# Router products moved into the norm, one-hot and permutation operands swapped, and a later scatter, in a four-layer kernel

**Profiler page.** How to read it: one execution, slowest core, us unless ns; L and a number is a source line. 1 busy time by engine, 2 the same in 40 slices (tenths; PEclk the granted TensorE clock), 3 DMA queues, 4 the chain that set the end, 5 groups by cost and what they waited for, 6 DMA issues and landing times. The chain is left out here.

```text
span 2401.3 us, 32563 instructions
## 1 busy us (share of the span) xinstructions
PE 1935.0 (81%) x11854; PEld 1202.7 (50%) x11921; DVE 1382.9 (58%) x1997; ACT 901.6 (38%) x1675; POOL 1026.5 (43%) x692
## 2 busy tenths in 40 slices
PE   4788888867699898878883598778856999868799
PEld 2333333322227666647562266578752566527554
DVE  0489898997653378867452366533224566634134
ACT  1656564534221322233231333535444344453221
POOL 0658586863000088831765433157773011101420
PEclk9999999999896689986996799769988899975899
DMA  5334343441100000002242100211143466403111
GB/s 175 124 120 153 123 150 124 141 148 44 72 1 1 4 1 1 1 1 89 75 86 65 31 1 2 105 30 51 49 98 82 114 164 164 111 22 140 29 60 62
DMA packets 99577, 180.71 MB, mean 75 GB/s; under 512 B 18316, under 2 KB 65307, under 8 KB 95226
## 3 DMA queue, kind: packets, MB, share of 16 engines
q1 hardware_dynamic: 88861, 157.58, 20.5%
q0 software_dynamic: 10560, 21.04, 3.7%
HBM read 139.88 MB, written 38.90 MB: 74 GB/s over the span
## 5 line engine op out<-in xcount | busy, mean ns | idle before, releaser
L3121 POOL TENSOR_TENSOR ma_dbu<-ma_dtu,ma_bsb 128x1024 f32<-128x1024 f32 x128 | 301.1, 2359 | 115.7 <-DVE ma_state L3159 115.7
L3159 DVE TENSOR_TENSOR_SCAN ma_state<-ma_da_ps,ma_dbu 128x1024 f32<-128x1024 f32 x128 | 292.2, 2283 | 66.1 <-ACT ma_da_ps L2968 65.7
L2836 PE MATMUL ma_y_ps<-ma_hc,ident 128*128 128x512 f32 x512 | 246.1, 603 | 1.1 <-DVE ma_hc L3168 1.1
L2968 ACT ACTIVATE ma_da_ps<-ma_dt,ma_a 128x512 f32<-128x512 f32 x256 | 169.5, 685 | 165.7 <-DVE ma_state L3159 165.5
L1432 POOL TENSOR_TENSOR h_pr<-h_q,h_kd 128x1408 f32<-128x1408 f32 x32 | 86.8, 2715 | 295.7 <-ACT h_vd L1523 295.0
L3168 DVE TENSOR_TENSOR ma_hc<-ma_state,ma_c_ps 128x1024 f32<-128x1024 f32 x128 | 156.1, 1220 | 16.7 <-PE ma_c_ps L2821 11.4
L2836 PEld LDWEIGHTS ma_y_ps<-ma_hc,ident 128*128 128x128 f32 x512 | 98.5, 192 | 84.5 <-issue 64.2
L2578 DVE TENSOR_REDUCE L3a_neg<-L3a_mx_ps 128x4 f32<-128x512 f32 x128 | 88.0, 688 | 91.0 <-PE L3a_mx_ps L2409 90.7
L2821 PE MATMUL ma_c_ps<-ma_bc,ma_pick 96*128 96x512 bf16 x256 | 78.8, 390 | 74.8 <-DVE ma_hc L3168 74.7
L2542 ACT ACTIVATE L3a_p<-L3a_st_ps 128x512 f32<-128x512 f32 x128 | 76.1, 596 | 138.9 <-PE L3a_st_ps L2435 138.6
L1470 PE MATMUL h_sc_ps<-h_pr,ident 128*128 128x256 f32 x512 | 120.8, 391 | 0.0
(11 more groups left out here) (422 smaller groups left out, 4370.3 us busy)
## 6 DMA issues: line engine op xcount, KB each, us to landing
ma_bsb<-ma_b_rows SPq DMA_DIRECT2D x128, 512.0 KB, 3.6
m_w<-in_m_w SPq DMA_DIRECT2D x6, 2048.0 KB, 12.4
L3a_q<-L_q_parts SPq DMA_DIRECT2D x48, 192.0 KB
L3a_k<-L_k_parts SPq DMA_DIRECT2D x48, 192.0 KB
L_out<-L3a_o_sb SPq DMA_DIRECT2D x32, 256.0 KB, 3.6
slots_sent<-r_rows SPq DMA_DIRECT2D x24, 256.0 KB, 2.6
slots_back<-m_out SPq DMA_DIRECT2D x20, 256.0 KB, 2.3
spread<-zeros SPq DMA_DIRECT2D x4, 1024.0 KB, 10.5
```

The lines of the kernel that those rows point to most:

```text
L2836: mm = nc.tensor.matmul(y_ps[:, t, :], c.ident[:, :], hc[:, n % 2, part_of(t)], start=False, stop=(j % NS == NS - 1))
L2968: mm = nc.scalar.activation(da_of(n)[:, t, :], dt[:, b % 2, h, part_of(t)], ACT.Exp, scale=a[:, j % NS, h:h + 1])
L3121: tt(dbu[:, n % 3, :], dtu[:, h, :], bsb[:, n % 4, :], ALU.mult).then_inc(S["dbu_ready"], 1)
L3159: nc.vector.tensor_tensor_scan(state[:, n % 2, :], da_of(n).rearrange("p t n -> p (t n)"), dbu[:, n % 3, :], 0.0, ALU.mult, ALU.add).then_ ...
```

**Timings so far.**

- median of 3 runs: 2416.64 us (2411.74 to 2428.04)
- profiled execution: its own time, its span: 2403.21 us, 2401.3 us
- TensorE busy (matmul): 1935.0 us, 81%
- TensorE busy (weight load): 1202.7 us, 50%
- VectorE, ScalarE, GpSimd busy: 1382.9 us (58%), 901.6 us (38%), 1026.5 us (43%)
- mean granted TensorE clock: 0.885
- last part of the slot stage: from 735 to 816 us
- dispatch of layer 1: logits from, token table from and to: 1074.8, 1114.4, 1142.0 us
- last mixture, experts: from 2218.9 us to the end

**Computes.**

```
layer 0, slots:      per group of 16 tokens and 64 slots: perm = one-hot of the token with the largest
                     logit; sel = x^T perm; inter = f2(relu(f1(sel) + bias)); out = inter perm^T
layer 1, 16 experts: h = adaln(x); logits = h Wg^T + bg; top 2, softmax; sum of 2 weighted experts
layer 2, 8 experts:  h = adaln(x); logits = h gate_w; top 2; sum of 2 weighted experts
layer 3, 7 experts:  h = layernorm(adaln(x)); top 2 with a capacity per expert; plus a shared expert
x = x + gate * out in each layer
```

**Patch.**

`stage_norm` takes a function for TensorE, and the dispatches give it their logit products: those of tile t are issued two tiles later, behind the norm's own products. The variance has three PSUM banks there in place of four. In the dispatch, the counting products stand between the turns of the blocks, four more filler products are issued, and the token table is built with `hot_high` stationary and `hot_low` moving, copied to SBUF, turned back and copied again. The last part of the slot stage places with 32 columns of the permutation as stationary operand and 128 columns of rows moving, in three buffers; its result is copied by ScalarE, turned back, and added by VectorE. In the last mixture, the scatter of expert e is issued behind the gather of expert e+4.

```diff
--- before.py
+++ after.py
@@ -241,14 +243,22 @@
 
                 def variance(t):
                     pe.wait_ge(ln["sq"], base + t + 1)
-                    nc.tensor.matmul(var_ps[:, t % 4, :], c.mean_w[:, :], sq[:, t % 2, :], start=True,
+                    nc.tensor.matmul(var_ps[:, t % VB, :], c.mean_w[:, :], sq[:, t % 2, :], start=True,
                                      stop=True).then_inc(ln["var"], 1)
+                def further(t):
+                    pe.wait_ge(ln["h"], base + t + 1)
+                    tensor_(t)
                 center(0)
                 center(1)
                 for t in range(NT):
                     variance(t)
                     if t + 2 < NT:
                         center(t + 2)
+                    if tensor_ and t >= 2:
+                        further(t - 2)
+                if tensor_:
+                    further(NT - 2)
+                    further(NT - 1)
 
             @block.scalar
             def _(act):
...
@@ -337,6 +348,15 @@
             return s.enter_context(nc.semaphore(f"{tag}_{name}"))
 
         wr, slot = c.router_w[tag], c.slot_numbers
+        lg_ps, logits = psum("lg_ps", full), sem("logits")
+
+        def logits_of(t):
+            for k in range(4 * t, 4 * t + 4):
+                mm = nc.tensor.matmul(lg_ps[:, k, :], c.h_t[:, k * P:(k + 1) * P], wr[:, :], start=True, stop=True)
+            if t == NT - 1:
+                mm.then_inc(logits, 1)
+        norm(logits_of)
+
         number = c.numbers[:, 0, PAIRS:] if by_row else c.numbers[:, 0, 0:PAIRS]
         number_by_block = c.numbers[:, 1, PAIRS:] if by_row else c.numbers[:, 1, 0:PAIRS]
         rank = c.numbers[:, 2, P - E:P].unsqueeze(1).to_broadcast(full)
...
@@ -378,10 +398,12 @@
 
             @block.tensor
             def _(pe):
-                for k in range(KT):
-                    mm = nc.tensor.matmul(lg_ps[:, k, :], c.h_t[:, k * P:(k + 1) * P], wr[:, :],
-                                          start=True, stop=True)
-                mm.then_inc(logits, 1)
+                def count(k):
+                    pe.wait_ge(hots_done, k + 1)
+                    flat = hots[:, k, :, :].rearrange("p k e -> p (k e)")
+                    nc.tensor.matmul(tot_ps[:, k, 0:KT * E], ones[:, :], flat, start=True, stop=True)
+                    nc.tensor.matmul(pre_ps[:, k, 0:KT * E], upper[:, :], flat, start=True,
+                                     stop=True).then_inc(counted, 1)
                 for q in range(NT):
                     if q >= 2:
                         pe.wait_ge(rows_ready, q - 1)
@@ -389,14 +411,10 @@
                         at = (4 * q + j) * P
                         mm = nc.tensor.transpose(tr_ps[:, q % 2, j * P:(j + 1) * P], c.h_t[:, at:at + P], c.ident[:, :])
                     mm.then_inc(turned, 1)
-                for k in range(2):
-                    pe.wait_ge(hots_done, k + 1)
-                    flat = hots[:, k, :, :].rearrange("p k e -> p (k e)")
-                    nc.tensor.matmul(tot_ps[:, k, 0:KT * E], ones[:, :], flat, start=True, stop=True)
-                    nc.tensor.matmul(pre_ps[:, k, 0:KT * E], upper[:, :], flat, start=True,
-                                     stop=True).then_inc(counted, 1)
+                    if q in COUNT_AT:
+                        count(COUNT_AT.index(q))
                 pe.wait_ge(rows_ready, NT)
-                for k in range(E - 2):
+                for k in range(E + 2):
                     nc.tensor.matmul(tr_ps[:, k % 2, :], c.mean_w[:, :], c.h_t[:, 0:TILE], start=True, stop=True)
                 for n, ch in enumerate(ORDER):
                     pe.wait_ge(low_done, n + 1)
...
@@ -407,9 +425,11 @@
                     else:
                         pe.wait_ge(high_dve, BY_DVE.index(ch) + 1)
                     for g in range(ch * CH, (ch + 1) * CH):
-                        mm = nc.tensor.matmul(token_ps[:, 0:NB], hot_low[:, g, :], hot_high[:, g, :],
+                        mm = nc.tensor.matmul(token_ps[0:NB, 0:P], hot_high[:, g, :], hot_low[:, g, :],
                                               start=(n == 0 and g == ch * CH), stop=(n == 7 and g == ch * CH + CH - 1))
                 mm.then_inc(token_done, 1)
+                pe.wait_ge(table_ready, 1)
+                nc.tensor.transpose(tr_ps[:, 0, 0:NB], table[0:NB, :], c.ident[0:NB, 0:NB]).then_inc(table_turned, 1)
 
             @block.scalar
             def _(act):
...
@@ -530,7 +550,9 @@
                     done(ts(owner[:, :], owner[:, :], float(E - 1), None, ALU.min))
                     done(nc.vector.tensor_copy(of_block[:, :], owner[:, :]))
                 dve.wait_ge(token_done, 1)
-                done(nc.vector.tensor_copy(token[:, :], token_ps[:, 0:NB]))
+                nc.vector.tensor_copy(table[0:NB, :], token_ps[0:NB, 0:P]).then_inc(table_ready, 1)
+                dve.wait_ge(table_turned, 1)
+                done(nc.vector.tensor_copy(token[:, :], tr_ps[:, 0, 0:NB]))
 
 
...
@@ -1130,10 +1151,13 @@
         w1, w3, w2 = (sb(n, [P, E + 1, F, P]) for n in ("w1", "w3", "w2"))
         loaded = sem("loaded")
 
+        def norm(logits_of):
+            stage_norm(c, c.h_t, c.h_t, lambda t: vec(c, "ln_g"), lambda t: vec(c, "ln_b"), tensor_=logits_of)
+
         def prefetch(sp):
             for dst, name in ((w1, "m3_w1"), (w3, "m3_w3"), (w2, "m3_w2")):
                 sp.dma_start(dst[:, :, :, :], ins[name]).then_inc(loaded, 16)
-        stage_dispatch(c, "r3", E, index, gates, token, prefetch, capacity=capacity, per=PER, by_row=True)
+        stage_dispatch(c, "r3", norm, E, index, gates, token, prefetch, capacity=capacity, per=PER, by_row=True)
 
         with ExitStack() as s2, nc.Block() as block:
             xt_ps, a_ps, b_ps, o_ps = (s2.enter_context(nc.psum_tensor(f"m3_{n}", [P, 2, TILE], F32))
...
@@ -1197,7 +1221,9 @@
                 for e in range(E):
                     if e + 3 < E:
                         fetch(e + 3)
-                    send(e)
+                    if e:
+                        send(e - 1)
+                send(E - 1)
 
             @block.tensor
             def _(pe):
...
@@ -3408,8 +3434,10 @@
 
 
         with ExitStack() as s4, nc.Block() as block:
...
-            out_rows = s4.enter_context(nc.sbuf_tensor("f0_out_rows", [P, 2, TILE], F32))
+            tr_ps = s4.enter_context(nc.psum_tensor("f0_tr_ps", [P, 3, TILE], F32))
+            o_ps, back_ps = (s4.enter_context(nc.psum_tensor(f"f0_{n}", [P, 2, TILE], F32)) for n in ("o_ps", "back_ps"))
+            out_rows = s4.enter_context(nc.sbuf_tensor("f0_out_rows", [P, 3, TILE], F32))
+            o_sb = s4.enter_context(nc.sbuf_tensor("f0_o_sb", [P, 2, TILE], F32))
             parts = P // 32
 
             def turned(k):
@@ -3417,50 +3445,75 @@
 
             def take_rows(eng, copy, k):
                 eng.wait_ge(S["o_turned"], k + 1)
-                if k >= 2:
-                    eng.wait_ge(S["o_mm"], k - 1)
-                copy(out_rows[:, k % 2, :], tr_ps[:, k % 2, :]).then_inc(turned(k), 1)
+                if k >= 3:
+                    eng.wait_ge(S["o_mm"], k - 2)
+                copy(out_rows[:, k % 3, :], tr_ps[:, k % 3, :]).then_inc(turned(k), 1)
 
             @block.tensor
             def _(pe):
                 def turn(k):
-                    if k >= 2:
-                        pe.wait_ge(turned(k), k // 2)
+                    if k >= 3:
+                        pe.wait_ge(turned(k - 3), (k - 3) // 2 + 1)
                     for j in range(parts):
                         g = k * GPT + 2 * j
-                        mm = nc.tensor.transpose(tr_ps[:, k % 2, j * P:(j + 1) * P],
+                        mm = nc.tensor.transpose(tr_ps[:, k % 3, j * P:(j + 1) * P],
                                                  sel[:, g:g + 2, :].rearrange("p g e -> p (g e)"), c.ident[:, :])
                     mm.then_inc(S["o_turned"], 1)
-                turn(0)
-                for k in range(KT):
-                    if k + 1 < KT:
-                        turn(k + 1)
+
+                def place(k):
                     t, q = divmod(k, TILE // P)
                     pe.wait_ge(turned(k), k // 2 + 1)
                     if q == 0 and t >= 2:
-                        pe.wait_ge(S["x_ready"], t - 1)
+                        pe.wait_ge(S["copied"], t - 1)
                     for j in range(parts):
                         at = k * P + j * 32
-                        mm = nc.tensor.matmul(o_ps[:, t % 2, q * P + j * 32:q * P + (j + 1) * 32],
-                                              out_rows[:, k % 2, j * P:(j + 1) * P], perm_t[:, at:at + 32],
-                                              start=True, stop=True)
+                        mm = nc.tensor.matmul(o_ps[j * 32:(j + 1) * 32, t % 2, q * P:(q + 1) * P], perm_t[:, at:at + 32],
+                                              out_rows[:, k % 3, j * P:(j + 1) * P], start=True, stop=True)
                     mm.then_inc(S["o_mm"], 1)
+
```

(78 more changed lines are left out.)

**Outcome.** Change in run time: -5.3%.

The changed kernel takes 2285.22 us (median of 4 runs, 2282.07 to 2293.55) against 2414.19 us on the same chip: 0.9468 of the time before, 95% interval 0.9413 to 0.9524. The profiled execution has a span of 2283.6 us, 117.7 us less than before. The two differences are not the same because the profiled execution of the kernel before was one of its fastest (2403.21 us, where the median is 2414.19).

What follows compares the result with a forecast made beforehand. TensorE sets the order in the touched stretches, at half rate in three. Savings of 26 (slots), 26 (table), 15 (logits) and 12 (last mixture) sum to 79, all on the path: 2416.6 - 79 = 2338 us, range 2305 to 2372 (8 in 10).

Steps and rivals of the forecast that it cites:

- Slots' last part: Last part of the slot stage: 13 instructions per block at 0.107 to 0.142 us, 45 to 58 us; about 26 saved.
- Token table: Table in the three dispatches: with 128 columns moving TensorE keeps up with VectorE, which waited 35.3 us; about 26 saved.
- Logits in the norm: Logits, 13 us alone three times, add about 7 us of TensorE within the norm at its clock; 15 saved in all.
- Last mixture: Transposes wait 22.4 us for gathered rows, 7.3 of it first fetch; sending one expert late saves about 12.
- the next limit is near: Last mixture: reason given for about 12 us saved when sending one expert late frees the waits beyond the first fetch.
- The way to the other side: Norms with logits at clock 0.5 lose 27 us, slots and table keep half clock, turns cost 10; about 2445; slower 0.01.

**Why the time fell by more than was predicted.**

The main cause of the gain is that three stretches in which TensorE was busy all the time at half its clock (0.50 to 0.52 in the slots' last part, the logits and the token tables) now run at the full one or nearer to it (1.00, 0.81 and 1.00), and the largest part of it is the slots' last part: with that part put back alone the kernel took 2333.9 us against 2285.2. Slots' last part, operand order of the token tables, order of the scatters and place of the logits, put back one at a time, cost 48.7, 23.8, 18.6 and 20.0 us, 111.1 together. The forecast of 2338 us had the half clock and the direction right; it missed the overlap of products in separate column groups, and every term of its sum came out too small; the first was off by the most.

- **Slots' last part: forecast 26 us less, measured 44.3.** The step that failed priced the eight placing instructions of a block like full-clock 128 by 128 products, at 0.107 to 0.142 us each. They cost 0.028 us (sixteen in a row last 0.65 us, eight 0.43), so that the mean block took 1.01 us where 1.4 to 1.8 were forecast. The change does two things at once, and the experiments separate them. With the old operand order and the moving operand widened from 32 columns to 128, the granted clock went from 0.50 to 0.96 and the stretch from 76.0 to 42.8 us: that is the clock, and the forecast had it. With the new order but all four products of a block writing the same 32 output partitions in 24 of the 32 blocks, the clock stayed at 1.00 and the stretch took 46.5 us against 31.3: that is the overlap of four products in four column groups, which the forecast missed. It can be read from the diff: the output slice `o_ps[j * 32:(j + 1) * 32, ...]` puts each of the four in a group of its own. The Trainium skill, "TensorEngine Tiling (Array Packing)", section "When to Use Tiling", lists this case: a moving operand of 32 columns calls for swapping it into the stationary place and four column tiles. The trace agrees: 0.107 us an instruction in one group, 0.028 in four, nearly four times.
- **Token table: forecast 26 us, measured 33.8 for the dispatch behind the logits.** The forecast put it all down to the operand order. With that put back alone, 18.2 us came back, in layers 2 and 3 only; layer 1's table ran at the full clock with 80 moving columns too. The step that failed is the narrow moving operand as the only cause of the half clock: TensorE had also paused 5.1 to 6.2 us ahead of each table before the change, its clock fell from 1.00 to 0.50 within these pauses, and it pauses 1.4 us at most after the change. The other 15.6 us came with the longer row of fillers and the moved counts; the logits' move has no part in them, as with the logits alone put back the stretches from the read of the logits to the first gather kept their length within 0.3 us. Which of fillers and counts carries the 15.6 us was not tried, and that the shorter pause is how they do it is argued, not shown.
- **Logits in the norm: forecast 15 us, measured 18.5 from each norm's first product to the read of the logits** (20.5 with the stretches ahead, which the change doesn't touch). With the logits put back the kernel took 20 us more by the medians, 15.4 by the spans. The price forecast for them, 7 us at full clock, is near what the trace has (0.82 us a tile, 6.6 for eight tiles; the last tiles run below the full clock). The term was right in kind and near in size.
- **Last mixture: forecast 12 us, measured 18.7.** With the scatter order put back the kernel took 19 us more. The forecast cut the gain below the 15.1 us of waits for later fetches (22.4 less 7.3) because "the next limit is near". The step that failed left the clock out. The time that TensorE's products stand idle fell by 12.5 us (25.1 to 12.6), which is the 12 of the forecast, but its products also took 6.2 us less (156.8 to 150.6) because the clock fell between the waits: it was 0.84 from 2250 to 2292 us, where most of the waits stood, and is 1.00 from 2150 to 2175 us in the changed kernel. The cycle of an expert fell from 14.2 to 8.2 us for three experts, and TensorE is busy for 69.4 of 72 us there now.
- **The way to the other side**, narrow products that pull the norm's clock down to 0.5 and narrow stationary operands that keep the half clock, did not come. Layer 1's norm with the logits in it had a clock of 0.50 in its first 6 us, 1.00 in the 16 us behind them and 0.59 in the last 5.7, 0.81 over the stretch, and so took 27.8 us in place of 32.3; slots and table run at 1.00. The time given for this way was also added up wrongly: its two losses, 27 and 10 us, give 2454 us and not 2445.

The range, 2305 to 2372, ended above the measured time because all four terms erred the same way, by 18, 8, 5 and 7 us in the table of stretches. With the measured terms the sum would have given 2299 us; most of what is left to 2285 is that the two profiled executions lie 117.7 us apart and the two medians 129.

**What to carry to other kernels.**

Where TensorE is busy all the time and its granted clock is about 0.5, look at the width of the moving operand and at the pause ahead of the stretch: streaming more columns, swapping the operands, or putting wide products between the narrow ones can halve the stretch. Where a product has 32 columns on one side, make them the stationary side and spread the products over four groups of 32 output partitions; the result may then have to be turned back, as here. Where one queue issues gathers and scatters in program order, put a scatter behind the gathers that do not need its data.

**What the runs showed of the hardware.**

- Doing more took less: four times the columns through as many products of the slots' last part took 42.8 us in place of 76.0, at a granted clock of 0.96 in place of 0.50 (0.50 from 738 to 740.5 us, 1.00 from 741 to 776).
- Four products in four column groups cost 0.22 us for eight instructions, in one group 0.85, the 0.22 and the 0.63 us by which a block grew there (0.107 each).
- Going over between products in 32-column groups and full-width turns costs TensorE's loads 0.17 and 0.20 us of "issue" each, about 12 us in the part (6.8 ahead of the turns and 5.0 ahead of the placing loads); with full-width products on both sides there is none. That is a third of what the part still takes.
- A stationary operand of 80, 72 or 21 columns in one group is no cheaper than one of 128: at full clock each instruction with 128 columns moving takes 0.11 us in all cases (96 instructions in 10.81 us at 21 columns, 80 in 9.10 us at 72, 80 in 8.99 us at 80, and 12 in 1.33 us at 128).
- Whether a narrow product loses the clock depends also on what stood ahead: 80 moving columns kept 1.00 after a pause of 0.39 us and wide fillers, while with 72, after a pause of 1.44 us, it fell 1.7 us into the table, and with 21 after 32 instructions at 1.00. The Trainium skill, "TensorE: Matmul & The Clock Gate", section "Why this matters for your kernels", warns of idle gaps between bursts; the tables before the change, where the clock fell from 1.00 to 0.50 within pauses of 5 to 6 us, are in line with it. Width has a part of its own, as the slots' last part shows: from 0.50 the clock came to 1.00 with 128 columns moving, and with 32 it was 0.50 from 738 to 816 us. It remains open what decided between the tables of 80 and of 72 columns.
